# A graph network stack: the maximum over 25 gathered rows, as one strided reduction or as a tree of two-operand maxima

## What was changed

The one `tensor_reduce`, which reads the slot with a stride of 128 elements, becomes five `tensor_tensor` maxima over contiguous columns: 12 rows against 12, then 6, 3 and 2 rows, all in place in the slot, then the last two rows into `agg`. `link` makes VectorE wait for the instruction before. The count on `reduced`, which frees the slot, is raised by the last one.

```diff
                 slot = t % GSLOTS
                 dve.wait_ge(gathered[slot], 16 * SAMPLES * ((3, 3, 2)[slot] * g + t // GSLOTS + 1))
-                V.tensor_reduce(out=agg[:, t, :], in_=gath[:, slot, :].rearrange("p (s c) -> p c s", c=C),
-                                axis=AX_X, op=ALU.max).then_inc(reduced, 1)
+
+                def rows(a, b):
+                    return gath[:, slot, a * C:b * C]
+
+                left = SAMPLES
+                while left > 2:
+                    half_left = left // 2
+                    link(V.tensor_tensor(rows(0, half_left), rows(0, half_left), rows(left - half_left, left), ALU.max))
+                    left -= half_left
+                V.tensor_tensor(agg[:, t, :], rows(0, 1), rows(1, 2), ALU.max).then_inc(reduced, 1)
```

## The program it belongs to

```python
h = jnp.maximum(_layernorm(x, axis=-1), 0.0)
# layer 0, for each batch element
scores = jnp.where(mask, -jnp.arange(N, dtype=jnp.float32), neg_inf)
vals, idx = jax.lax.top_k(scores, 25)
feats = jnp.where(valid[..., None], x[idx], neg_inf)
agg = feats.max(axis=2)                      # [N, 128], the step that changes
agg = jnp.where((degree <= 25)[..., None], jnp.maximum(agg, 0.0), agg)
out = jax.nn.relu(jnp.concatenate([X, agg], -1) @ W + b)
# layers 1 and 2: graph attention over the same adjacency (softmax over rows, over columns)
# layer 3: two relational convolutions with ELU
```

## Baseline

| | |
|---|---|
| timed, median of 3 | 2119.47 us |
| profiled execution's own span | 2722.4 us |
| VectorE (DVE) busy | 1623.3 us (60%) |
| GpSimd (POOL) busy | 1467.6 us (54%) |
| TensorE (PE) busy | 1051.8 us (39%) |
| ScalarE (ACT) busy | 692.7 us (25%) |
| gathers (L322), x1392 | 1444.9 us, mean 1.038 us |
| idle VectorE before L727 (residual addition of layer 0) | 439.2 us |

### One profiled run, no edit

The page is one execution under the profiler, slowest core; times in us unless marked ns, Lnnn a source line. Parts: engine busy times, 40 slices in busy tenths (PEclk is TensorE's granted clock), DMA queues, the critical chain, the costliest instruction groups (busy, mean ns, idle before and its releaser), DMA issues.

```text
span 2722.4 us, 18254 instructions
## 1 busy us (share of the span) xinstructions
PE 1051.8 (39%) x5238; PEld 686.8 (25%) x5254; DVE 1623.3 (60%) x2542; ACT 692.7 (25%) x1133; POOL 1467.6 (54%) x1437
## 2 busy tenths in 40 slices
PE   0000035454234533245345351445043452434857
PEld 0000022422123221132225221233031421223435
DVE  8436238664576736667289563867266672865464
ACT  1001023231222312223134221323032231322343
POOL 5775727546475464664747474754736547456000
PEclk9999986665576756667576665777566675756889
DMA  4355223233242332422323332422314223223100
GB/s 131 74 63 108 58 32 55 33 72 90 42 59 36 82 77 40 55 48 76 78 40 60 71 93 45 58 48 77 80 34 56 48 76 71 41 37 52 17 0 9
DMA packets 92723, 157.96 MB, mean 58 GB/s; under 512 B 25334, under 2 KB 59132, under 8 KB 92604
## 3 DMA queue, kind: packets, MB, share of 16 engines
q0 software_dynamic: 47936, 104.95, 24.2%
q1 hardware_dynamic: 44668, 51.66, 5.9%
HBM read 147.33 MB, written 9.18 MB: 57 GB/s over the span
## 4 chain that ended last, share of the span: by engine, by line
issue 31%; DVE 25%; another core or an unknown queue 24%; PE 14%; ACT 5%; DMA 0%; SPq 0%; DVEq 0%; ACTq 0%
DVE top L603 5%; PE psB L969 4%; DVE key L605 4%; DVE agg L628 3%; DVE score L649 3%; PE psA L891 2%; DVE tmp L639 1%; PE psA L933 1%; DVE stats L566 1%; DVE key L592 1%; ACT maskT L399 1%; PE psD L917 1%; PE psA L956 1%; PE psB L860 1%
## 5 line engine op out<-in xcount | busy, mean ns | idle before, releaser
L322 POOL DMA_INDIRECT gath<-h_rows,idx x1392 | 1444.9, 1038 | 1051.7 <-issue 711.6
L628 DVE TENSOR_REDUCE agg<-gath 128x128 f32<-128x3200 f32 x64 | 356.4, 5577 | 62.6 <-issue 43.7
L603 DVE MAX8 top<-key 128x8 f16<-128x1024 f16 x256 | 308.1, 1220 | 24.2 <-remote 6.9
L727 DVE SCALAR_TENSOR_TENSOR xs<-psA,xs 128x512 f32<-128x512 f32 x16 | 11.1, 692 | 439.2 <-PE psA L956 438.9
L605 DVE MATCH_REPLACE8 key<-top,key 128x1024 f16<-128x1024 f16 x192 | 231.3, 1208 | 0.0
L383 ACT ACTIVATE prob<-score,negmax 128x1024 f32<-128x1024 f32 x128 | 147.0, 1148 | 251.4 <-DVE negmax L649 126.3
L969 PE MATMUL psB<-prob,gz 128*128 128x512 f32 x256 | 144.0, 696 | 158.7 <-ACT gz L393 149.8
L891 PE MATMUL psA<-mask,score 128*128 128x512 bf16 x752 | 165.7, 379 | 3.2 <-issue 1.4
L422 ACT ACTIVATE hn<-xs,shift,root 128x128 f32<-128x128 f32 x168 | 66.9, 480 | 386.6 <-DVE shift L579 217.7
L917 PE MATMUL psD<-ident_bf,mask 128*128 128x128 bf16 x512 | 55.0, 281 | 245.2 <-issue 110.8
L860 PE MATMUL psB<-ident,hn 128*128 128x128 f32 x192 | 53.1, 425 | 240.8 <-issue 151.9
(11 more groups left out here) (126 smaller groups left out, 1991.8 us busy)
## 6 DMA issues: line engine op xcount, KB each, us to landing
raw<-in_adj_dram SPq DMA_DIRECT2D x64, 512.0 KB
gath<-h_rows,idx POOLq DMA_INDIRECT x1392
h<-in_x_dram SPq DMA_DIRECT2D x8, 512.0 KB
h_rows<-h SPq DMA_DIRECT2D x8, 512.0 KB
xs<-in_x_dram SPq DMA_DIRECT2D x8, 512.0 KB
gath<-blank POOLq DMA_DIRECT2D x8, 512.0 KB
out_dram<-xs SPq DMA_DIRECT2D x8, 512.0 KB
gath<-blank POOLq DMA_DIRECT2D x6, 640.0 KB
```

Of the source, the lines that this page charges most:

```text
L322: nc.gpsimd.indirect_dma_start(out=gath[:, t % GSLOTS, s * C:(s + 1) * C], out_offset=None, in_=h0_rows[q][:, :], in_offset=bass.IndirectO ...
L603: last_pass[t] = step(V.max(top[:, t, eight], keys))
L628: V.tensor_reduce(out=agg[:, t, :], in_=gath[:, slot, :].rearrange("p (s c) -> p c s", c=C), axis=AX_X, op=ALU.max).then_inc(reduced, 1)
```

## On the chip

Slower: a run takes 3.6% more time than it did.

With the tree the kernel takes 2191.95 us (median of 4 runs, 2189.06 to 2196.26) against 2119.4 us before: a ratio of 1.0357 (95% interval 1.0339 to 1.0375), so 3.6% slower. The profiled execution after spans 2189.8 us, about what the timed runs take; the first profiled execution of the kernel before had been 603 us longer than its timed runs. A second one of the same kernel, taken for the experiments, spans 2106.0 us, and the kernel after is compared with that one from here on.

A forecast was written before the change was run, and what follows sets the result against it. No engine alone was taken to bound the kernel. Some 55 us of VectorE's saving, less 20 us charged for GpSimd's delayed gathers, gave 35 us faster than 2119.4 us: 2085 us, range 2030 to 2150.

The forecast's parts named there:

- The size of the tree: VectorE, per tile: tree with waits 4.15 us against the reduction's 5.58 us; saves about 1.4 us, 91 us in all.
- What GpSimd would lose: Gathers on GpSimd: half of the tiles meet running gathers, each delaying them 2 to 3 us; about 80 us lost.
- this loss would be slack: GpSimd's waits, 147.5 us for freed slots and more for indices, absorb most of its loss; only 20 us charged.
- 60% of VectorE's saving would reach the end: VectorE: some 55 of the 91 us saved shorten the kernel; the rest falls into waits for TensorE and ScalarE.
- The rival that it named: GpSimd already limits; tree holds each tile's gathers 3 us, VectorE's saving is lost: about 2170 us; chance of slower 0.26.

## Afterwards

### Why the prediction was wrong

It forecast 2085 us, in a range of 2030 to 2150; the kernel took 2191.95 us. The main cause: GpSimd issues 1392 gathers back to back and sets the time of the kernel both before and after. The tree reads two SBUF inputs per instruction, and gathers that begin during such an instruction wait for its end: 63 of the 64 trees held two gathers each. The gathers together became 84.5 us longer (1467.7 to 1552.2 us), and the profiled span 83.8 us longer.

- **The size of the tree: right.** The sum from shorter instructions gave 4.15 us per tile against 5.58 us; the five levels and their waits took 4.13 us. Single levels were off by up to 0.1 us, the two widest too high and the three narrowest too low, and this nearly cancelled.
- **What GpSimd would lose: right in its cause, and in its size by luck.** It was put at about 80 us, from a gather that had taken 3.52 us beside two-input instructions instead of 0.94 us; it was 84.5 us. Its two factors were off in opposite ways: half of the 64 tiles at 2 to 3 us each were assumed, and the traces show 1.3 us per tile over all of them (84.5 / 64), since a gather waits for the end of one level and not of the whole tree: 63 trees held one gather in the level of 1536 columns, by 1.01 us on average, and one in the level of 384, by 0.34 us. The Trainium skill states the rule behind it ("SBUF — State Buffer", section "Who interferes with whom"): a Vector instruction with two SBUF inputs contends with a GpSimd instruction that reads SBUF, and on this chip a reduction never contends. The traces agree for gathers: of 287 that began under the strided reduction 285 took at most 0.953 us (the other two began less than 0.03 us before its end), and 132 that began in the tree's in-place levels lost 85.0 us.
- **That this loss would be slack: wrong, and the step that failed.** The prediction charged 20 of the 80 us, since GpSimd waited 147.5 us for freed slots and more for indices. Those waits came from a profiled execution 603 us longer than the timed one. In an undisturbed execution of the same kernel GpSimd waited 17.3 us for VectorE in all, 16.4 of them before the first gather. There was no slack, so the whole loss reached the end: with the tree the profiled span became 83.8 us longer, where the prediction had charged 20.
- **That 60% of VectorE's saving would reach the end: wrong.** It expected 55 us. With the reduction cut to 18 rows, which takes as long as the tree and has one input, the kernel took 2108.63 us against 2117.0 us: 0.3%. With 121 us of one-input reduction added it took 2119.05 us, the same as before. VectorE had been waiting for gathers and the blank rows copied behind them, 166.1 + 129.6 = 296 us in front of the reductions, and a shorter maximum only lengthened that: to 373.4 us with 18 rows, and to 453.5 us with the tree, where the gathers also came later.
- **The rival that it named was what happened.** GpSimd as the limit, its gathers held up by the tree, with 2170 us. That estimate was 22 us too low and was no real sum, as 3 us for each of 64 tiles would have made 192 us. The evidence for it stood in the profile: 1392 gathers 1.25 us apart are 1740 us, 82% of the timed 2119 us, before any lengthening. With the gathers at their measured 1444.9 us and 0.30 us between each two, 418 us, they filled 1863 us; with 21 us before the first and 175 to 203 us behind the last (175 in a second, undisturbed profile, 203 in the first) that leaves 32 to 60 us of the timed run for all further waits of GpSimd and for its 32 direct copies of 0.59 us, where the long profile showed 340 us of waits for VectorE.
- One level alone shows the price again: with the 1536-column maximum put in front of an unchanged reduction the kernel took 2180.49 us, 3.0% more. A one-input reduction of the same 1.77 us that also writes into the slot took 2113.36 us beside 2116.24 us. So neither the added wait nor a write into the slot costs, but the second input. And it is the second input in SBUF, not the kind of instruction: inside `tensor_tensor` instructions with one input in PSUM 17 of 17 gathers ran at their usual length (at most 0.953 us), and inside such an instruction with both inputs in SBUF 14 of 14 took 1.07 to 1.24 us.

### What to carry to other kernels

Where GpSimd issues indirect DMAs without a pause, a VectorE instruction is priced by how many SBUF inputs it has beside how long it runs: 4.1 us of two-input maxima per tile cost more here than 5.6 us of a one-input reduction. The Trainium skill, "VectorE: DVE Perf Modes", section "Rules for kernel authors", calls a reduction the slowest operation and suggests to restructure it; here restructuring took 93 us (1.45 us in each of 64 tiles) off VectorE's work and made the kernel 3.6% slower. The number of inputs is not the whole price, as the next section shows: one instruction with a single SBUF input held gathers too. So look in the trace for gathers that are longer than usual, and for what VectorE ran beside them. And where a profiled execution is much longer than the timed ones, the waits in it are not slack: add up the busy time and the fixed gaps of each engine and hold the sum against the timed run before calling any engine free.

### What the runs showed of the hardware that was not expected

Under the tree the hold is all or nothing. Of the 132 gathers that began inside one of its in-place levels, the 126 that were held ended 0.81 to 0.83 us after that level did; the six that began within 0.045 us of the level's start ran at their usual length. At 0.944 us undisturbed, a held gather would have done some 0.13 us of its work before (an estimate, 0.944 - 0.818).

An instruction with one SBUF input can hold gathers as well. The write of the mask (`tensor_scalar`, 128x8192 bf16, line 727 of the kernel after, 2.3 to 2.5 us) held all six gathers that began inside it, which took 2.61 to 2.76 us, and it stopped one that had been under way for 0.45 us:

```profile
779.00 2.86 POOL L322 DMA_INDIRECT gath<-h_rows,idx  x1 [0.30 <-issue]
779.45 2.29 DVE L727 TENSOR_SCALAR mask<-kinds 128x8192 bf16<-128x8192 bf16 x1 [2.73 <-issue]
```

That gather ended 0.12 us after the write. In the second profile of the kernel before seven of the same eight writes lengthened a gather, to 2.44 to 2.70 us; the writes cost the gathers 11.6 us there and 12.2 us here, so they are no part of the difference between the kernels. What sets this instruction apart from the reductions, which held none, was not tested.

GpSimd's direct copies into the same slots, which have no index to read, are not held by instructions with two inputs: all 32 of the kernel after took 0.587 to 0.618 us, and with the 1536-column maximum put in front of the reduction four of them began with 1.2 us of a two-input instruction still to run and took 0.595 to 0.602 us. In the timeline of the kernel after:

```profile
1463.82 0.94 POOL L322 DMA_INDIRECT gath<-h_rows,idx  x1 [0.30 <-issue]
1463.96 1.27 DVE L688 SCALAR_TENSOR_TENSOR prob<-hn,score 128x512 f32<-128x512 f32 x2
1464.76 0.59 POOL L351 DMA_DIRECT2D gath<-blank  x1
1465.32 1.29 DVE L695 TENSOR_TENSOR tmp<-prob,score 128x512 f32<-128x512 f32 x2
1465.66 1.20 POOL L322 DMA_INDIRECT gath<-h_rows,idx  x1 [0.30 <-issue]
```

The first gather had 0.14 us behind it when the two-input instruction began, and was not held. The copy began while that instruction ran and took 0.59 us, its usual time; the gather behind it took 1.20 us under the next pair. The rule of the Trainium skill ("SBUF — State Buffer", section "Who interferes with whom"), that it is SBUF reads of GpSimd that meet the second input, would fit both, as the gather takes its indices from SBUF; that it is this read which waits was not tested by itself.

The speed of a reduction differs with how it reads: 3200 elements, 25 to a result in steps of 512 B, took 5.57 us (1.74 ns an element), while 1536 elements, two to a result in steps of 3072 B, took 1.77 us (1.15 ns an element), the same rate as a two-input maximum per column. Whether the length or the step sets the rate was not separated; the reduction with the longer step was the faster one.
